# A fused attention, router and expert kernel: the head in parts of two tiles, and GpSimd's inverse deviations for the second routing batch

## The chip, the cores and the metric

One Trainium2 chip; the program runs on 8 cores, each with its own eighth of the output. The metric is the device time of the slowest core in microseconds (us), the median of several executions. TensorE does the matrix products, VectorE and ScalarE work on rows and tiles, GpSimd does small operations and some transfers, and SyncE issues most transfers.

## The reference

For x of 8 x 1024 x 256, xn is x normalised over its last axis. The result is x, plus a linear attention of xn, plus a mixture of experts of xn. Cut to what matters:

```python
xn = _layernorm(x)
# attention: S = lam * S + k v ; o = q . S (16 heads), then rms norm, norm_weight and o_w
# experts:
scores = softmax(xf @ w_gate.T)                       # 8 experts, 4 groups
s = (scores + expert_bias).reshape(N, G, E // G)
group_scores = top_k(s, 2)[0].sum(-1); top_groups = top_k(group_scores, 2)[1]
topk_idx = top_k(masked, 2)[1]; weights = take_along_axis(original, topk_idx)
routed_in = xf[flat_idx] * weights                    # grouped products w1, w3, w2
shared = silu(xf @ sw1.T) * (xf @ sw3.T) @ sw2.T
out = shared.at[flat_idx].add(routed_out)
```

`flat_idx` holds expert numbers (0 to 7), so what is routed goes to eight rows of the output only, and each core makes one of them. For that it needs the router's result for all 8192 tokens.

## The kernel before, in words

Every core holds its own 1024 tokens (`own`, 8 tiles of 128 tokens, loaded in 4 parts of two tiles) and reads the other 7168 tokens with the features on partitions (`xt`, 7 pieces of 1 MB). Each engine has one program written out by hand; an engine waits on semaphores and never changes its order, so the order in the code is the schedule.

**The head.** VectorE makes mean and variance of each part (`layer_norm`, L506 to L512), GpSimd raises the variance to the power -0.5 (`token_scale`, L318), ScalarE and VectorE normalise one tile each into `xn` (L402, L755), TensorE transposes the tiles (`transposes(i)`, L889) and ScalarE copies them to `xnt` (`copy_x`, L366). A `copy_x` takes 512 tokens of one half of the features, so it waits for two parts. Then come the "up" products (`up_part(i, m, n)`, L898: tokens `i`, hidden half `m`, first or second weight `n`). Between these, small products with `ones` (`keep_clock`, L983) fill gaps.

**The middle.** For piece `j`, `route_x(j)` (L910 with `wgx`) and `route_squares(j)` (L910 with `wsq`) sum logits, means and mean squares of all tokens into one PSUM bank; the squares come from ScalarE (`squares(j)`, L374). After pieces 1 to 3 and again after 4 to 7 the bank is copied (`copy_logits`, L386) and transposed (`route_transposes(b)`, L953), and VectorE routes batch `b`: `route_stats` (variance and its inverse root by Newton steps), `route_scale`, an exponential on ScalarE, `route_scores`, `route_groups`, `route_ranks`, `own_part`, `route_places`, `route_rows`, `row_parts`. `row_x` products (L1051) go to `p_s`, the row's hidden values, which GpSimd multiplies (L335, `row_h`); TensorE waits for them at L1059 and L1060.

**The tail.** `o_part(i)` and `d_part(i)` (L960) are the output products of attention and of the shared expert. `p_count` (L1102) sums what was picked; VectorE makes `ends` and then `weights(q)` (`past`, `hot`, `ws`, L834 to L845) for four chunks; TensorE transposes them (`weight_transposes(q)`, L1112); ScalarE copies chunk 0 and VectorE casts chunks 1 to 3 (`copy_weights`, L850); `gather(n)` (L1128), a Silu on ScalarE and `reduce(n)` (L1143) follow for n = 0 to 7. VectorE's order there is `weights(0)`, `weights(1)`, `route_rows(1)`, `row_parts(1)`, cast 1, `weights(2)`, cast 2, `weights(3)`, cast 3.

SyncE's transfers go out in the order own 0, own 1, up weights, own 2, own 3, the 7 pieces; ScalarE's queue loads `small`, `identity`, `x_row` and `consts`.

## Time and profile before

| what | us |
|---|---|
| median of 3 runs (78.52 to 78.74) | 78.61 |
| the profiled execution | 77.89 |
| its span, slowest core (core 7) | 76.1 |
| spans of the 8 cores | 75.0 to 76.1 |

The busy shares of the span are 93% for TensorE, 75% VectorE, 62% ScalarE, 19% GpSimd. The profiled execution took 77.89 us, of which 76.1 us lie between the first and the last instruction of core 7. All numbers of the trace are in us from the start of that span. In a timeline row the first number is the start and the second the time to the last end; matmul records overlap, so the time from one row's start to the next row's start is what TensorE spends. A product in f32 leaves two records, so `x4` is two products.

### The profile page before, as it was taken

How to read it: one execution, taken by the hardware profiler on the slowest of the kernel's cores; microseconds unless marked ns; L12 is line 12 of the kernel's file. 1: busy time of each engine (PE TensorE's matmuls, PEld its weight loads, DVE VectorE, ACT ScalarE, POOL GpSimd, SP SyncE). 2: the span in 40 equal slices, each digit the busy share in tenths (PEclk: the TensorE clock that was granted, in tenths of full speed). 3: DMA queues.
4: the chain of work that ended last, by engine and by line, in shares of the span. 5: the costliest groups of instructions: out<-in, count | busy, mean ns of one | idle time of the engine just before them, and what ended most of it. 6: DMA issues, size and time to landing. Idle time of an engine off the chain costs nothing.

```text
span 76.1 us, 1854 instructions; the slowest of 8 cores (75.0 to 76.1 us)
## 1 busy us (share of the span) xinstructions
PE 70.6 (93%) x720; PEld 46.0 (60%) x720; DVE 57.1 (75%) x192; ACT 47.5 (62%) x70; POOL 14.2 (19%) x34
## 2 busy tenths in 40 slices
PE   3999699999999999999999999999999959999970
PEld 3999475455554343353454888288786737677750
DVE  2065699699999599999999999999969875682210
ACT  0296265579991999976096299936435594769200
POOL 6031535600000003900000205051180040000000
PEclk9999999999999999999999999999999999999999
DMA  0879989999999999959989960019249958033100
GB/s 0 250 142 289 294 266 342 325 353 336 377 299 332 360 351 347 280 185 297 286 181 314 353 194 4 0 26 198 52 78 194 209 213 139 8 138 113 33 0 1
DMA packets 5256, 15.52 MB, mean 204 GB/s; under 512 B 632, under 2 KB 896, under 8 KB 5120
## 3 DMA queue, kind: packets, MB, share of 16 engines
q1 hardware_dynamic: 4216, 13.63, 56.0%
q0 software_dynamic: 576, 1.57, 11.3%
q10 hardware_dynamic: 456, 0.21, 1.2%
q8 instruction: 5, 0.08, 0.5%
q14 instruction: 3, 0.02, 0.1%
HBM read 12.79 MB, written 1.05 MB: 182 GB/s over the span
## 4 chain that ended last, share of the span: by engine, by line
PE 81%; DMA 7%; DVE 5%; POOL 1%; issue 1%; ACT 1%; SPq 1%; DVEq 0%
PE pair L898 20%; PE pair L960 17%; PE pair L910 15%; DMA own<-x_own 7%; PE pair L1143 6%; PE pair L1128 4%; PE pair L1112 3%; PE pair L983 2%; PE pair L1071 2%; PE pair L889 2%; PE pair L1084 2%; PE pair L919 1%; PE pair L953 1%; POOL rstd L318 1%; DVE stats L506 1%; DVE ws_tr_sb L850 1%
## 5 line engine op out<-in xcount | busy, mean ns | idle before, releaser
L898 PE MATMUL pair<-xnt,wup 128*128 128x512 f32 x32 | 16.2, 614 | 0.0
L983 PE MATMUL pair<-ones 128*128 128x128 f32 x48 | 9.1, 354 | 1.3 <-DVE ones_b L750 1.3
L489 ACT ACTIVATE xt<-pair 128x1024 f32<-128x1024 f32 (+1 forms) x9 | 8.1, 929 | 2.9 <-PE pair L1128 2.9
L983 PEld LDWEIGHTS pair<-ones 128*128 128x128 f32 x48 | 8.2, 261 | 1.5 <-DVE ones_b L750 1.3
L960 PE MATMUL pair<-wdn,xn 128*128 128x256 f32 x32 | 8.1, 392 | 0.0
L898 PEld LDWEIGHTS pair<-xnt,wup 128*128 128x128 f32 x32 | 5.2, 189 | 4.5 <-issue 4.2
L374 ACT ACTIVATE sq_b<-xt 128x2048 f32<-128x2048 f32 x4 | 7.6, 1912 | 0.4 <-DMA xt<-x_t 0.4
L960 PE MATMUL pair<-wo,e_sb 128*128 128x256 f32 x32 | 7.7, 384 | 0.0
L910 PE MATMUL pair<-xt,wgx 128*32 128x256 f32 x112 | 7.4, 382 | 0.0
L960 PEld LDWEIGHTS pair<-wdn,xn 128*128 128x128 f32 x32 | 5.7, 189 | 1.7 <-issue 0.8
L960 PEld LDWEIGHTS pair<-wo,e_sb 128*128 128x128 f32 x32 | 5.8, 190 | 0.9 <-issue 0.2
L506 DVE BATCH_NORM_STATS2 stats<-own 128x6 f32<-128x256 f32 x8 | 3.0, 414 | 4.0 <-DMA own<-x_own 4.0
L374 ACT ACTIVATE sq<-xt 128x2048 f32<-128x2048 f32 x3 | 5.6, 1908 | 0.0
L910 PEld LDWEIGHTS pair<-xt,wgx 128*32 128x32 f32 x112 | 3.3, 109 | 3.4 <-issue 1.5
L333 POOL TENSOR_TENSOR rms<-rms,power 128x8 f32<-128x8 f32 x1 | 2.5, 2549 | 15.2 <-DVE rms L554 15.2
L402 ACT ACTIVATE xn<-own,shift,rstd 128x256 f32<-128x256 f32 x5 | 2.9, 596 | 3.2 <-POOL shift L321 3.2
L1143 PE MATMUL pair<-xt,ws 128*32 128x128 f32 x128 | 4.9, 278 | 0.0
L1128 PE MATMUL pair<-a_blk,ws_tr_sb 64*128 64x256 f32 x32 | 3.7, 322 | 0.8 <-DVE ws_tr_sb L850 0.8
L318 POOL TENSOR_TENSOR rstd<-var_eps,power 128x2 f32<-128x2 f32 x4 | 2.9, 721 | 6.0 <-DVE neg_mean L512 6.0
L441 ACT ACTIVATE xt<-pair,rms 128x256 f32<-128x256 f32 x6 | 2.5, 468 | 2.2 <-PE pair L960 2.2
L850 DVE CAST ws_tr_sb<-pair 128x512 fp32r<-128x512 f32 x3 | 2.1, 692 | 2.2 <-PE pair L1112 2.2
L1128 PEld LDWEIGHTS pair<-a_blk,ws_tr_sb 64*128 64x128 f32 x32 | 2.3, 184 | 2.3 <-DVE ws_tr_sb L850 1.0
(190 smaller groups left out, 128.9 us busy)
## 6 DMA issues: line engine op xcount, KB each, us to landing
xt<-x_t SPq DMA_DIRECT2D x7, 1024.0 KB, 17.5
xt<-w SPq DMA_DIRECT2D x4, 512.0 KB, 6.9
own<-x_own SPq DMA_DIRECT2D x4, 256.0 KB, 6.4
sq<-w SPq DMA_DIRECT2D x1, 1024.0 KB, 12.1
own<-xt POOLq DMA_DIRECT2D x2, 512.0 KB, 4.7
out_own<-own SPq DMA_DIRECT2D x4, 256.0 KB
wup<-w_up SPq DMA_DIRECT2D x1, 512.0 KB, 6.9
own<-xt POOLq DMA_DIRECT2D x2, 256.0 KB, 5.1
```

The lines of the kernel that those rows point to most:

```text
L318: G.tensor_tensor(rstd[:, at], var_eps[:, at], power[:, :].to_broadcast([P, OT]), ALU.pow)\
L374: A.activation(sq_of[a][:, :, h * HALF:h * HALF + HALF], xt[:, :, HALF * j:HALF * j + HALF], ACT.Square).then_inc(sq_ready, 1)
L402: A.activation(xn[:, n, :], own[:, n, :], ACT.Identity, bias=shift[:, n:n + 1], scale=rstd[:, n:n + 1]).then_inc(xn_ready[i], 1)
L489: A.activation(s_rows[:, n % ROW_BUFS, part], z[n % 2][:, part], ACT.Silu).then_inc(row_act_ready, 1)
L506: V.bn_stats(stats[:, t, :], own[:, t, :]).then_inc(stat_step, 1)
L850: V.tensor_copy(ws_t[q], p_wst).then_inc(ws_sb, 1)
L898: last = T.matmul(up[i][2 * m + n], wup[:, k, cols], xnt[:, i, k, :], start=(k == 0), stop=(k == KC - 1))
L910: last = T.matmul(to[:, halves, :], w[:, SLOT * slot:SLOT * slot + SLOT], groups[:, c, halves, :], start=(start and j == 0), stop=(stop an ...
L960: last = T.matmul(bank_of[:, t * DIM:(t + 1) * DIM], rows_of(t, k), w[:, k, :], start=(k == 0), stop=(k == KC - 1))
L983: T.matmul(bank[6][:, 0:P], ones[:, :], ones[:, :], start=True, stop=True)
L1128: last = T.matmul(z[n % 2][:, u * TILE + j * DIM:u * TILE + (j + 1) * DIM], ws_t[q][rows_u, at * P:(at + 1) * P], a_blk[rows_u, :, :].rear ...
L1143: last = T.matmul(p_acc[SLOT * c:SLOT * c + SLOT, :], ws[:, 8 * n + j, :], s_rows[:, n % ROW_BUFS, at * HID:(at + 1) * HID], start=(n == 0 ...
```

## The change

- **Head.** `transposes(i)` writes one bank for each part, and `copy_x(i)` copies one part (256 tokens, both halves of the features) and waits for one part only. ScalarE's order becomes: normalise 0, copy 0, normalise 1, copy 1, normalise 2 and 3, copy 2, copy 3, then the row. The up products of the first 512 tokens are split in `early` and `late` (256 tokens each); the up weights come in two loads, the second of them after own 3, followed there by `consts`, which leaves ScalarE's queue. `CLOCK_PRODUCTS` goes from 14 to 12, the fillers after it from 6 to 4. VectorE does parts 2 and 3 ahead of the row, and the first scan ahead of the parameters.
- **Middle.** Half of `up_part(0, 1, 0)` moves behind `route_x(3)`; the products to `p_s` move ahead of `route_transposes(1)`; `up_part(1, 1, 0)` stands whole ahead of `route_squares(5)`.
- **Routing of batch 1.** ScalarE copies mean and mean square of batch 1 to `stat_sb`; GpSimd makes the variance and its power -0.5 (32 values a partition), ahead of `row_h` in its queue. `route_stats(1)` goes; `route_differences` (a maximum and a subtraction) stays on VectorE. The reciprocal of batch 1, `own_part(1)` and `route_places(1)` move behind `weights(1)`.
- **Tail.** `o_part(1)` stands ahead of L1059, `d_part(1)` behind L1060; `p_count` ahead of the transposition of `a_parts`; `o_part(3)` and `d_part(3)` are cut in four pieces and spread between the weight transpositions and the gathers.

TensorE's queue in the head, from the first up product to the first product with `wgx`. Before:

```order
L898 MATMUL pair<-xnt,wup 128x512 [waits xnt_ready,up_in]
L898 MATMUL pair<-xnt,wup 128x512 [waits xnt_ready]
L1004 MATMUL pair<-qk,cst 128x2 [waits setup,cst_in]
L898 MATMUL pair<-xnt,wup 128x512 [waits setup]
L889 MATMUL pair<-ident,xn 128x128 [waits xn_ready2]
L889 MATMUL pair<-ident,xn 128x128 x3
L898 MATMUL pair<-xnt,wup 128x512
L889 MATMUL pair<-ident,xn 128x128 [waits xn_ready3]
L889 MATMUL pair<-ident,xn 128x128 x3
L898 MATMUL pair<-xnt,wup 128x512 [waits setup]
L898 MATMUL pair<-xnt,wup 128x512
```

Now, from the first up product to the transpositions of part 2 (the late halves follow, and parts 2 and 3 between them):

```order
L944 MATMUL pair<-xnt,wup 128x256 [waits xnt_ready,up_in0]
L944 MATMUL pair<-xnt,wup 128x256 x3
L938 MATMUL pair<-ident,xn 128x128 [waits xn_ready1]
L938 MATMUL pair<-ident,xn 128x128 x3
L944 MATMUL pair<-xnt,wup 128x256 [waits up_in1]
L944 MATMUL pair<-xnt,wup 128x256
L944 MATMUL pair<-xnt,wup 128x256 [waits setup]
L944 MATMUL pair<-xnt,wup 128x256
L938 MATMUL pair<-ident,xn 128x128 [waits xn_ready2]
L938 MATMUL pair<-ident,xn 128x128 x3
```

The first four half products now stand ahead of the transpositions of part 1, which had stood, with fillers, ahead of every up product.

GpSimd's queue after its power of `rms`. Before:

```order
L333 TENSOR_TENSOR rms<-rms,power 128x8 [waits ms_read]
L335 TENSOR_TENSOR row_h<-row_act,row_up 64x128 [waits row_silu]
L337 TENSOR_SCALAR row_rms<-row_rms 128x1 [waits row_ht_ready]
L339 TENSOR_TENSOR row_rms<-row_rms,power 128x1 [waits row_rms_ready]
L341 TENSOR_TENSOR row_en<-row_e,row_rms 128x64 [waits row_rms_ready]
```

Now:

```order
L348 TENSOR_TENSOR rms<-rms,power 128x8 [waits ms_read]
L357 TENSOR_TENSOR newton_t<-stat_sb 128x32 [waits stat_copied]
L359 TENSOR_TENSOR half_var<-stat_sb,newton_t 128x32 [waits pow_step]
L361 TENSOR_SCALAR half_var<-half_var 128x32 [waits pow_step]
L363 TENSOR_TENSOR tok_rstd<-half_var,power 128x32 [waits pow_step]
L365 TENSOR_TENSOR row_h<-row_act,row_up 64x128 [waits row_silu]
```

Four operations now stand ahead of the multiplication of the row, the last of them a power of 32 values a partition.

TensorE's queue in the tail, from the transposition of `a_parts` or from `p_count` to the second weight transposition. Before:

```order
L1099 MATMUL pair<-ident,a_parts 128x128 [waits h_ready,a_step,zeros_set]
L1102 MATMUL pair<-picked,ones_b 128x128 [waits picked_ready]
L1102 MATMUL pair<-picked,ones_b 128x128 x3
L960 MATMUL pair<-wo,e_sb 128x256 [waits o_drained]
L960 MATMUL pair<-wo,e_sb 128x256 x3
L1112 MATMUL pair<-ident,ws 128x128 [waits ws_ready]
L1112 MATMUL pair<-ident,ws 128x128 x3
L960 MATMUL pair<-wdn,xn 128x256 [waits d_drained,h_ready]
L960 MATMUL pair<-wdn,xn 128x256
L1128 MATMUL pair<-a_blk,ws_tr_sb 128x256 [waits a_ready,ws_sb]
L1128 MATMUL pair<-a_blk,ws_tr_sb 128x256 x3
```

Now:

```order
L1144 MATMUL pair<-picked,ones_b 128x128 x3
L1150 MATMUL pair<-ident,a_parts 128x128 [waits h_ready,a_step,zeros_set]
L1006 MATMUL pair<-wo,e_sb 128x256 [waits o_drained]
L1006 MATMUL pair<-wo,e_sb 128x256
L1158 MATMUL pair<-ident,ws 128x128 [waits ws_ready]
L1158 MATMUL pair<-ident,ws 128x128 x3
L1006 MATMUL pair<-wo,e_sb 128x256 [waits o_drained]
L1006 MATMUL pair<-wo,e_sb 128x256
L1174 MATMUL pair<-a_blk,ws_tr_sb 128x256 [waits a_ready,ws_sb]
L1174 MATMUL pair<-a_blk,ws_tr_sb 128x256 x3
```

Between `p_count` and the first weight transposition there were four output products and now there are two; the other two stand behind it, and the products of `d_part(3)` have moved one place later each.

The diff, cut to the parts that the order does not show:

```diff
-CLOCK_PRODUCTS = 14
+CLOCK_PRODUCTS = 12
@@ SyncE
             for i in range(OWN_PARTS):
                 if i == 2:
-                    sp.dma_start(wup[:, :, :], w_up.rearrange("p (k n) -> p k n", k=KC)).then_inc(up_in, 16)
+                    load_up(0)
                 sp.dma_start(own[:, OT * i:OT * i + OT, :], x_ov[i]).then_inc(own_in[i], 16)
+            load_up(1)
+            sp.dma_start(cst[:, :], consts).then_inc(cst_in, 16)
@@ ScalarE
             def copy_x(i):
-                for k in range(KC):
-                    act.wait_ge(tp_ready, 2 * i + k + 1)
-                    A.activation(xnt[:, i, k, :], tp[i][k], ACT.Copy).then_inc(xnt_ready, 1)
+                at = OT * P * (i % 2)
+                act.wait_ge(tp_ready, i + 1)
+                A.activation(xnt[:, i // 2, :, at:at + OT * P], tp[i], ACT.Copy).then_inc(xnt_ready, 1)
...
             copy_logits(1)
+            act.wait_ge(lt_ready, 2)
+            A.activation(stat_sb[:, :, :, :], stat_of(1)[:, :, :, EO:STAT], ACT.Copy).then_inc(stat_copied, 1)
             silu(1, 0)
@@ VectorE
+            route_differences()
+            gate_mul(1, 0)
             own_part(0)
             route_places(0)
             route_rows(0)
             row_parts(0)
-            route_stats(1)
             route_scale(1)
-            gate_mul(1, 0)
             gate_mul(1, 1)
...
-            dve.wait_ge(row_ready, 3)
+            dve.wait_ge(row_ready, 2)
             weights(0)
             weights(1)
+            own_part(1)
+            route_places(1)
             route_rows(1)
```

## Rows read from the trace of the kernel before

**Rows 1.** Span and granted clock of the slowest core.

```profile
core 7: 76.1 us, clock 1.000
```

**Rows 2.** Timeline of TensorE, head (start, time, engine, line, out<-in, form, count).

```profile
8.32 0.63 PE L889 MATMUL pair<-ident,xn 128*128 128x128 f32 x4 [0.29 <-DVE xn L755]
...
15.65 1.88 PE L898 MATMUL pair<-xnt,wup 128*128 128x512 f32 x4
17.46 1.07 PE L919 MATMUL pair<-xnt,wgx 128*32 128x256 f32 x16
...
19.21 1.05 PE L910 MATMUL pair<-sq,wsq 128*32 128x256 f32 x16
```

**Rows 3.** Timeline of ScalarE, head and first logits.

```profile
10.16 1.08 ACT L366 ACTIVATE xnt<-pair 128x512 f32<-128x512 f32 x2 [0.53 <-PE pair L889]
...
16.60 1.92 ACT L374 ACTIVATE sq<-xt 128x2048 f32<-128x2048 f32 x1
...
24.67 0.60 ACT L386 ACTIVATE l_sb<-pair 128x512 f32<-128x512 f32 x1 [1.58 <-PE pair L926]
```

**Rows 4.** Timeline of TensorE around the first logits' transpositions.

```profile
23.88 0.63 PE L926 MATMUL pair<-xt,wsq 128*32 128x256 f32 x8
24.45 1.13 PE L898 MATMUL pair<-xnt,wup 128*128 128x512 f32 x2
25.41 0.60 PE L953 MATMUL pair<-ident,l_sb 128*128 128x128 f32 x4
25.84 1.02 PE L898 MATMUL pair<-xnt,wup 128*128 128x512 f32 x2
26.80 1.07 PE L910 MATMUL pair<-xt,wgx 128*32 128x256 f32 x16
```

**Rows 5.** Timeline of TensorE, middle and tail.

```profile
44.09 1.99 PE L960 MATMUL pair<-wdn,xn 128*128 128x256 f32 x8
45.93 1.89 PE L960 MATMUL pair<-wo,e_sb 128*128 128x256 f32 x8
...
56.21 0.39 PE L1102 MATMUL pair<-picked,ones_b 128*128 128x128 bf16 x4
...
58.50 0.66 PE L1112 MATMUL pair<-ident,ws 128*128 128x128 f32 x4
...
60.62 0.65 PE L1112 MATMUL pair<-ident,ws 128*128 128x128 f32 x4
62.06 0.50 PE L1128 MATMUL pair<-a_blk,ws_tr_sb 64*128 64x256 f32 x4 [0.78 <-DVE ws_tr_sb L850]
...
63.46 0.60 PE L1112 MATMUL pair<-ident,ws 128*128 128x128 f32 x4
```

**Rows 6.** The chain that ended last (start, time, piece).

```profile
41.13 0.57 PE pair L1051 x16
```

**Rows 7.** Timeline of VectorE.

```profile
29.63 1.21 DVE L562 TENSOR_TENSOR sq<-sq 128x1024 f32<-128x1024 f32 x1
...
46.04 0.46 DVE L629 TENSOR_TENSOR prob<-prob,tok_rstd 128x288 f32<-128x288 f32 x1
...
54.77 0.42 DVE L719 TENSOR_TENSOR picked<-rank,cst 128x256 bf16<-128x256 bf16 x1
...
61.32 0.69 DVE L850 CAST ws_tr_sb<-pair 128x512 fp32r<-128x512 f32 x1 [0.57 <-PE pair L1112]
...
62.91 0.28 DVE L845 TENSOR_TENSOR ws<-hot,row_wl 128x128 f32<-128x128 f32 x1
```

**Rows 8.** Timeline of GpSimd: powers of 2, 8 and 1 values a partition; the row's product.

```profile
5.10 0.71 POOL L318 TENSOR_TENSOR rstd<-var_eps,power 128x2 f32<-128x2 f32 x1 [3.24 <-DVE neg_mean L512]
...
29.79 2.55 POOL L333 TENSOR_TENSOR rms<-rms,power 128x8 f32<-128x8 f32 x1 [15.24 <-DVE rms L554]
...
42.41 0.45 POOL L335 TENSOR_TENSOR row_h<-row_act,row_up 64x128 f32<-64x128 f32 x1 [10.07 <-ACT row_up L434]
...
46.67 0.57 POOL L339 TENSOR_TENSOR row_rms<-row_rms,power 128x1 f32<-128x1 f32 x1
```

More of the change, by code:

```diff
@@ L333, in _, with by_chunk @@
             G.tensor_tensor(rms[:, :], rms[:, :], power[:, :].to_broadcast([P, OWN_TILES]), ALU.pow).then_inc(rms_ready, 1)
+            tail = slice(CT * BATCHES[1][0], CT * BATCHES[1][1])
+            v, t = half_var[:, tail], newton_t[:, tail]
+            mean, square = stat_sb[:, :, :, 0], stat_sb[:, :, :, 1]
+            def by_chunk(x):
+                return x.rearrange("p (a t) -> p a t", t=CT)
+            pool.wait_ge(stat_copied, 1)
+            G.tensor_tensor(by_chunk(t), mean, mean, ALU.mult).then_inc(pow_step, 1)
+            pool.wait_ge(pow_step, 1)
+            G.tensor_tensor(by_chunk(v), square, by_chunk(t), ALU.subtract).then_inc(pow_step, 1)
+            pool.wait_ge(pow_step, 2)
+            G.tensor_scalar(v, v, LN_EPS, None, ALU.add).then_inc(pow_step, 1)
+            pool.wait_ge(pow_step, 3)
+            G.tensor_tensor(tok_rstd[:, tail], v, power[:, :].to_broadcast([P, 2 * CT]), ALU.pow).then_inc(pow_step, 1)
             pool.wait_ge(row_silu, 2)
@@ L405, in _ @@
             normalize(0, [0])
+            copy_x(0)
             normalize(1, [0])
-            copy_x(0)
+            copy_x(1)
+            normalize(2, range(OT))
+            normalize(3, [0])
+            copy_x(2)
+            copy_x(3)
             act.wait_ge(row_step, 6)
@@ L451, in _ @@
             A.activation(exp_first[:, :], power[:, :], ACT.Exp)
+            drain_d(0)
+            router_exp(1)
+            A.activation(silu_first[:, :], power[:, :], ACT.Silu)
             act.wait_ge(row_h_tr, 1)
@@ L766, in _ @@
             done(V.reciprocal(lam[:, :], lam[:, :]))
+            for k in range(KC):
+                done(V.tensor_tensor(wgx_blocks[:, k, :, 0:EO], wg[:, k, :].unsqueeze(1).to_broadcast([P, SLOTS, EO]),
+                                     top[:, 0:EO].unsqueeze(1).to_broadcast([P, SLOTS, EO]), ALU.subtract))
+            normalize(3, [1])
             dve.wait_ge(row_in, 16)
@@ L1050, in _ @@
                 for c in range(4):
-                    last = T.matmul(p_s[SLOT * c:SLOT * c + SLOT, :], row_x[:, k, :], wup[:, k, c * P:(c + 1) * P],
+                    last = T.matmul(p_s[SLOT * c:SLOT * c + SLOT, :], row_x[:, k, :], wup[:, c % 2, k, c // 2, :],
                                     start=(k == 0), stop=(k == KC - 1))
             last.then_inc(s_ready, 1)
+            route_transposes(1)
+            up_part(1, 1, 1)
             pe.wait_ge(o_scaled, KC)
             o_part(0)
+            pe.wait_ge(down_in, 16)
+            d_part(0)
+            o_part(1)
             pe.wait_ge(row_sq_ready, 1)
@@ L1060, in _ @@
             T.transpose(p_ht, row_h[:, :], ident[0:2 * SLOT, 0:2 * SLOT]).then_inc(row_h_tr, 1)
-            pe.wait_ge(down_in, 16)
-            d_part(0)
-            o_part(1)
+            d_part(1)
             pe.wait_ge(row_ht_ready, 2)
@@ L1074, in _ @@
             last.then_inc(ab_ready, 1)
-            d_part(1)
+            o_part(2)
             pe.wait_ge(ab_copied, 1)
@@ L1146, in reduce @@
                 last.then_inc(reduced, 1)
-            o_part(3)
+            o_part(3, [0])
             weight_transposes(0)
-            d_part(3, [0])
+            o_part(3, [1])
             gather(0)
             gather(1)
+            d_part(3, [0])
             weight_transposes(1)
+            d_part(3, [1])
             for n in range(NTT // 8):
@@ L1213 @@
     shared = {
-        "w_up": rows(np.concatenate([np.asarray(L0_ffn_sw1).T, np.asarray(L0_ffn_sw3).T], axis=1)),
+        "w_up": np.stack([rows(np.concatenate([np.asarray(w).T[:, m * HID:(m + 1) * HID]
+                                               for w in (L0_ffn_sw1, L0_ffn_sw3)], axis=1)) for m in range(2)]),
         "w_down": rows(np.asarray(L0_ffn_sw2).T),
```

147 lines of the change are left out of this document (75 added, 72 removed).

## The prediction

> **What bounds the kernel now.** I read the spans first [rows 1]: 76.1 us on core 7, with the granted clock full through the span. The chain of waits, by engine, then gives TensorE most of the span, and the table of its waits is short. In the timeline TensorE's rows follow one another without a gap from the first up product to the tail [rows 2, 4, 5]; the one long wait behind the head is the 0.78 us ahead of the third gather, where VectorE casts the transposed weights [rows 5]. So the kernel is bound by TensorE's own queue. An edit gains only where it fills a gap in it, and loses wherever a block that covered another engine's answer becomes shorter. I go through the change by that rule. Times are differences of starts on core 7, plus is later. The profiled execution took 77.89 us, 1.8 us more than its span and 0.7 us less than the median of 78.61; I add the difference of the span to both.
>
> **Head.** The transpositions of part 0 start at 8.32, released by VectorE's normalised tile [rows 2]; VectorE's order up to there is unchanged. A copy starts 0.70 after a block of four transpositions (60.62 to 61.32, [rows 5, 7]) and takes 0.60 for 512 values [rows 3], so the first up product can start at 9.7. From there TensorE needs: six groups of half products, of 4 records each, 0.92 a group (a block of 8 records at 256 columns is 1.84, 44.09 to 45.93 [rows 5]; 4 records at 512 columns are 1.81 [rows 2], so that cutting a product in two costs nearly nothing), three blocks of transpositions at 0.43 [rows 4], and 0.14 for `p_qk` (estimate, one product). That is 5.5 + 1.3 + 0.15 = 7.0, and the first product with `wgx` would start at 16.7 to 16.8, where it was 17.46 [rows 2]: a gain of 0.65 there. The fillers that go cost nothing: they stood in gaps.
>
> ScalarE takes that gain back. The copy of part 3 starts 0.70 behind its transpositions (15.4), so at 16.1. It ends at 16.7, and now the row's normalisation stands between it and `squares(1)`. Two activations in a row start 0.5 apart (1.08 for two, [rows 3]), so `squares(1)` starts at 17.1, not at 16.60, and ends 1.92 later [rows 3], at 19.0. TensorE would be at `route_squares(1)` 1.75 behind the first `wgx` product (17.46 to 19.21 [rows 2]), at 18.5. It waits 0.5 and starts at 19.05: **-0.15**. On a core whose own parts land early the end of the span is 1.1 us earlier today (75.0 on the fastest), and there the same working leaves nothing. The second load of up weights is needed at 12.0 only; were it late, the cost would be one to one, and I take 0.
>
> **First logits.** Behind `route_x(3)` comes half of `up_part(0, 1, 0)`: +0.92 and 0.1 for the switch from narrow weights (0.96 for two records where 0.86 is their share of 1.72, [rows 4]), so +1.05. `up_part(0, 1, 1)`, two pieces of 0.96 each [rows 4], becomes two halves of 0.53: -0.86. But the first of these covered ScalarE's copy of the logits: from the end of the mean-square products to the transpositions there pass 0.96 (24.45 to 25.41), of which 0.22 are the way to ScalarE, 0.60 its copy, the rest the way back [rows 3, 4]. Only 0.53 of it is covered now, so TensorE waits 0.43. Sum **+0.6**.
>
> **Middle.** The second half of `up_part(1, 1, 0)` moves ahead: +0.86, and behind `route_squares(7)` the products to `p_s` (0.57, [rows 6]) cover the second copy of the logits instead of it, so that the same 0.97 pass with a new wait of 0.4. The 0.57 and the transposition of `a_parts` (0.11, estimate: a quarter of 0.43) are gone from later places, and 0.2 to 0.3 for switches go, as `up`, `o_part(0)`, `d_part(0)` and `o_part(1)` now follow one another. +0.86 - 0.57 - 0.11 - 0.25 = **-0.05**.
>
> **GpSimd's power.** It stands ahead of `row_h`, for which TensorE waits ahead of L1109. The trace has no power of 32 values. Rows 8 have 0.57 for 1, 0.71 for 2 and 2.55 for 8 [rows 8]. The step from 1 to 2 is 0.14. With it 8 values would take 1.55; the measured 2.55 begins at 29.79, in the middle of VectorE's sum of squares (29.63 to 30.84, [rows 7]), and the surplus of 1.0 is what that sum overlaps. Low end: 0.57 + 31 x 0.14 = 4.9. High end, taking the step from 2 to 8 as it is (0.307): 0.71 + 30 x 0.307 = 9.9. I take 5.0. Let u be the start of `up_part(1, 1, 1)`. The transpositions start at u - 0.43, the copy of the statistics 0.70 later and takes 0.2 to 0.3 (estimate, a tenth of a block's values), GpSimd has them at u + 0.6. Three small operations of some 0.3 with gaps make 1.1, the power 5.0, `row_h` 0.45 [rows 8]: ready at u + 7.3. TensorE is there after 1.72 and three blocks of 1.8, at u + 7.1. A wait of **+0.2** (0 to 0.4). The other user is VectorE's `route_scale(1)`, at u + 6.7. From its start (46.04) to the end of `picked` (55.19) there pass 9.15 [rows 7]; one gate product and the reciprocal leave that stretch (0.9), so `picked` comes at u + 15.0, and TensorE reaches `p_count` at u + 16.4. VectorE has 1.4 to spare: relieving it of the Newton steps gains nothing, since it was not awaited. ScalarE's `row_ht` copies, now behind the exponential and a table load, are just in time as well.
>
> At `p_count` the sum is -0.15 + 0.6 - 0.05 + 0.2 = +0.6, to +0.7 with the roundings.
>
> **Tail.** From `p_count` to the first weight transposition 2.29 pass, VectorE's chain [rows 5]; nothing in it changes. TensorE had blocks of 1.95 for it. Now it has 0.23 + 0.11 + 0.92, and idles 1.0. The other half of `o_part(3)` then lies behind the first transposition, in the open: from the first to the second it was 2.12 (58.50 to 60.62) and will be 2.12 + 0.92 = 3.04. From the second to the third it was 2.84 (60.62 to 63.46), with the 0.78 wait in it. The half of `d_part(3)` now covers that wait, as meant; TensorE alone would be through after 1.9. But VectorE starts the cast 0.70 behind the transpositions, and the weights of chunk 2 end 1.87 behind the start of the cast (61.32 to 63.19, [rows 7]): 0.70 + 1.87 + 0.15 = 2.72. So 2.29 + 3.04 + 2.72 = 8.05 against 7.25: **+0.8**. What follows is paced as before. VectorE's moved work (`own_part(1)` to `row_parts(1)`, some 2.2) fits between `weights(1)` and the cast.
>
> **Sum.** +0.7 + 0.8 = **+1.5**: 79.4 for the profiled execution, span 77.6, and 80.1 for the median.
>
> **The rivals.**
>
> 1. *The covers hold: faster.* TensorE sets the time after the change as it does before. For: it does so through the whole of the profile, and each of my waits is the difference of two chains, right to 0.1 or 0.2 at best. Then the waits of 0.5, 0.43, 0.4 and 0.2 go, and 0.85 ahead of the third weight transposition: 1.5 - 2.4 = -0.9, **77.7**. It decides where ScalarE's copy is back within 0.5 of the last product; the row says 0.96 [rows 4], which speaks against it.
>
> 2. *VectorE holds GpSimd up: slower still.* The 8-value power took 1.0 more than the line through 1 and 2 values, beside a VectorE addition of two operands of 1024 [rows 7, 8]. In the new power's stretch VectorE does the gate product, `own_part(0)` to `row_parts(0)`. If they take as much once more, the wait for `row_h` grows by 1.0: **81.1**. The Trainium skill, GPSIMD Engine Reference, section Specifications, says that GpSimd's SBUF interfaces are shared with VectorE, with contention where a VectorE instruction has two SBUF inputs. By that rule this rival is the plain case; the 2.55 row agrees with it as to the start of an operation. Against it as to the rest: behind the addition VectorE did two more such operations inside the same 2.55, and the row has no surplus left for them.
>
> 3. *The power goes by the step from 2 to 8 values.* 9.9 instead of 5.0 lands on the wait for `row_h` at one to one: +4.9, **85.0**. Against it: then 1 and 2 values should lie 0.3 apart, and they lie 0.14 apart [rows 8].
>
> 4. *The waits are half as long*, because the new order shifts both sides: **78.6**, no change.
>
> **How the numbers follow.** The forecast (79.2 to 81.0) has 0.55, rival 1 0.17, rival 2 0.13, rival 3 0.07, rival 4 0.08. A measurement of this kernel can tell 0.3%, 0.24 us, from no change. Faster: rival 1, 0.17 and a little of rival 4, so 0.18. Same 0.07. Slower 0.75. The range goes from 78.2, within which lie the forecast, rivals 2 and 4, to 81.5; it leaves out rivals 1 and 3.
>
> **What would show each step.** The first `wgx` product near 16.8 on a late core; `squares(1)` near 17.1 and a wait of TensorE on it of about 0.5; two waits of some 0.4 on `l_sb`; the power near 5 us, `row_h` ready within 0.4 of TensorE; `p_count` 0.7 later, an idle 1.0 ahead of the first weight transposition, no wait for the cast ahead of the third gather, and a wait for VectorE's weights ahead of the third transposition. The prediction is wrong if the power is not near 5, if the head gains more than ScalarE takes back, or if the tail's third transposition does not wait.

## The result and the profile after

| what | before | after |
|---|---|---|
| median, us | 78.67 (78.52 to 79.11) | 81.21 (80.25 to 83.57) |
| ratio, 95% interval | | 1.023 [1.013, 1.033] |
| the profiled execution, us | 77.89 | 80.89 |
| its span, slowest core, us | 76.1 | 79.1 |
| busy share of TensorE and GpSimd | 93%, 19% | 89%, 29% |

In some executions one or two cores show a lower granted clock and the time is longer (81.53 and 83.57 of the changed kernel's four, and the one behind the row of e5 below): the medians in us hold these executions too, the ratios leave them out.

The changed kernel is slower: by 1.8 us by the ratio (interval 1.0 to 2.6), and by 2.5 by the stages of the traces below. The forecast was 1.5 us (80.1, range 78.2 to 81.5). The direction and the range held; by the ratio the size is inside the interval, by the stages it is 1.0 us short, and those 1.0 are what the experiments had to find. The spans of the two slowest cores lie 3.0 apart, of which 0.5 is that part 0's transpositions start later on core 6 (8.80 against 8.32).

The span of the slowest core against [rows 1], and the shares of the chain that ended last in the changed kernel:

```profile
core 6: 79.1 us, clock 0.997
```

```profile
PE 54%; POOL 14%; DVE 11%; DMA 7%; ACT 5%; issue 5%; SPq 0%; DVEq 0%; ACTq 0%
PE pair L956 12%; PE pair L1006 10%; PE pair L944 9%; DMA own<-x_own 7%; POOL tok_rstd L363 7%; PE pair L1189 6%; PE pair L1174 4%; POOL row_rstd L343 3%; PE pair L1158 3%; DVE stats L539 3%; PE pair L1118 2%; ACT sq L403 2%; PE pair L1130 2%; POOL rstd L333 2%; PE pair L999 2%
```

The chain now goes through two more powers of GpSimd, L363 and L343. TensorE's timeline on core 6, the rows that answer [rows 2, 4, 5]:

```profile
10.21 1.97 PE L944 MATMUL pair<-xnt,wup 128*128 128x256 f32 x8 [0.33 <-ACT xnt L395]
...
17.25 1.07 PE L965 MATMUL pair<-xnt,wgx 128*32 128x256 f32 x16
...
19.75 1.07 PE L956 MATMUL pair<-sq,wsq 128*32 128x256 f32 x16 [0.57 <-ACT sq L403]
...
26.19 0.70 PE L944 MATMUL pair<-xnt,wup 128*128 128x256 f32 x2
27.07 0.66 PE L999 MATMUL pair<-ident,l_sb 128*128 128x128 f32 x4 [0.17 <-ACT l_sb L415]
...
39.88 0.62 PE L1096 MATMUL pair<-wup,row_x 128*32 128x128 f32 x16
40.83 0.66 PE L999 MATMUL pair<-ident,l_sb 128*128 128x128 f32 x4 [0.33 <-ACT l_sb L415]
41.32 1.88 PE L944 MATMUL pair<-xnt,wup 128*128 128x512 f32 x4
...
46.49 1.89 PE L1006 MATMUL pair<-wo,e_sb 128*128 128x256 f32 x8
49.13 0.58 PE L1109 MATMUL pair<-row_sq,avg 128*128 128x1 f32 x4 [0.76 <-POOL row_h L365]
...
58.40 0.39 PE L1144 MATMUL pair<-picked,ones_b 128*128 128x128 bf16 x4
...
60.69 0.66 PE L1158 MATMUL pair<-ident,ws 128*128 128x128 f32 x4 [0.92 <-DVE ws L891]
...
63.77 0.60 PE L1158 MATMUL pair<-ident,ws 128*128 128x128 f32 x4
64.21 1.03 PE L1006 MATMUL pair<-wdn,xn 128*128 128x256 f32 x4
65.17 0.50 PE L1174 MATMUL pair<-a_blk,ws_tr_sb 64*128 64x256 f32 x4
66.34 0.66 PE L1158 MATMUL pair<-ident,ws 128*128 128x128 f32 x4 [0.67 <-DVE ws L891]
```

Where before one wait stood behind the head, there are now six: for the squares, for both copies of the logits, for `row_h`, and two for VectorE's weights. The wait for the cast ahead of the third gather is gone (65.17). GpSimd's timeline, which answers [rows 8]:

```profile
14.50 2.51 POOL L343 TENSOR_TENSOR row_rstd<-row_var,power 8x1 f32<-8x1 f32 x1 [1.09 <-DVE row_neg L830]
...
41.82 0.24 POOL L357 TENSOR_TENSOR newton_t<-stat_sb 128x32 f32<-128x32 f32 x1 [7.77 <-ACT stat_sb L462]
42.13 0.38 POOL L359 TENSOR_TENSOR half_var<-stat_sb,newton_t 128x32 f32<-128x32 f32 x1
42.61 0.44 POOL L361 TENSOR_SCALAR half_var<-half_var 128x32 f32<-128x32 f32 x1
43.13 5.44 POOL L363 TENSOR_TENSOR tok_rstd<-half_var,power 128x32 f32<-128x32 f32 x1
48.54 0.45 POOL L365 TENSOR_TENSOR row_h<-row_act,row_up 64x128 f32<-64x128 f32 x1
```

The big power took 5.44. The surprise is in the first row: the power of a single value for the row took 2.51. Before, on core 7, it stood ahead of VectorE's work on parts 2 and 3 and took 0.54:

```profile
10.50 0.54 POOL L326 TENSOR_TENSOR row_rstd<-row_var,power 8x1 f32<-8x1 f32 x1 [1.50 <-DVE row_neg L773]
```

VectorE and ScalarE at that place in the changed kernel:

```profile
14.35 2.32 DVE L554 TENSOR_TENSOR_SCAN e_sb<-lam,xnt 128x512 f32<-128x512 f32 x2
```

```profile
16.49 0.60 ACT L395 ACTIVATE xnt<-pair 128x512 f32<-128x512 f32 x1 [0.93 <-PE pair L938]
17.30 0.60 ACT L443 ACTIVATE row_n<-row,row_shift,row_rstd 8x256 f32<-8x256 f32 x1 [0.21 <-POOL row_shift L345]
17.80 1.89 ACT L403 ACTIVATE sq<-xt 128x2048 f32<-128x2048 f32 x1
```

The power starts 0.15 behind the start of the two scans (one row, x2) and ends 0.34 behind their end. ScalarE's `row_n` waits for it, here 0.21, and `squares(1)` stands behind `row_n`. The power takes 2.51 on all eight cores; on three of them (1, 2 and 7) the wait of `row_n` is 0.63 to 1.31. VectorE beside the big power, at the wait for it and in the tail:

```profile
44.29 0.28 DVE L770 TENSOR_TENSOR own_ranks<-rank,own_one_b 128x256 bf16<-128x256 bf16 x1
...
48.68 0.63 DVE L674 TENSOR_TENSOR prob<-prob,tok_rstd 128x288 f32<-128x288 f32 x1 [2.57 <-POOL tok_rstd L363]
...
56.87 0.42 DVE L765 TENSOR_TENSOR picked<-rank,cst 128x256 bf16<-128x256 bf16 x1
58.82 0.29 DVE L899 TENSOR_REDUCE count<-pair 128x8 f32<-128x128 f32 x1 [1.52 <-PE pair L1144]
...
64.41 0.69 DVE L896 CAST ws_tr_sb<-pair 128x512 fp32r<-128x512 f32 x1 [0.43 <-PE pair L1158]
...
66.00 0.28 DVE L891 TENSOR_TENSOR ws<-hot,row_wl 128x128 f32<-128x128 f32 x1
```

VectorE idles 2.57 for the power and is still done with `picked` (57.29) 1.1 ahead of the count's product (58.40); it then idles 1.52. To see what each stage costs, I took the time between the starts of the same rows on each core, and the median over the eight cores. The stages run from part 0's transpositions (T0) to the first product with `wgx` (W), `route_squares(1)` (Q), `route_x(4)` (X), `up_part(1, 1, 1)` (U), the count (C), the second and third weight transposition (t2, t3) and the end of the span (E). All experiments are in it; the sections below give their edits. The last column is the median of the whole, not the sum of medians. Where no edit touches them, these stages agree to 0.1, but for T0-W, which follows the arrival of the tokens. A median hides cores: W-Q of the changed kernel is 2.43 to 2.50 on five cores and 2.93 to 2.99 on the three whose `row_n` waits longest.

| kernel | T0-W | W-Q | Q-X | X-U | U-C | C-t2 | t2-t3 | t3-E | T0-E |
|---|---|---|---|---|---|---|---|---|---|
| before | 9.14 | 1.75 | 7.58 | 12.44 | 16.97 | 4.41 | 2.84 | 12.64 | 67.78 |
| after | 8.44 | 2.50 | 8.33 | 13.23 | 17.10 | 5.38 | 2.57 | 12.72 | 70.29 |
| e1 | 8.44 | 2.43 | 8.33 | 13.23 | 16.12 | 5.38 | 2.57 | 12.67 | 69.20 |
| e2 | 8.44 | 2.50 | 8.33 | 13.23 | 17.09 | 4.41 | 3.23 | 12.64 | 69.89 |
| e3 | 8.44 | 1.75 | 8.47 | 13.23 | 17.08 | 5.39 | 2.57 | 12.69 | 69.63 |
| e4 | 8.45 | 2.50 | 7.87 | 12.45 | 16.97 | 5.38 | 2.57 | 12.69 | 68.89 |
| e5 | 8.44 | 1.75 | 8.30 | 12.45 | 17.52 | 4.41 | 3.23 | 12.65 | 68.77 |
| e6 | 8.44 | 1.75 | 8.30 | 12.45 | 17.52 | 4.42 | 2.40 | 12.69 | 67.97 |
| e7 | 8.43 | 2.51 | 8.33 | 13.23 | 16.68 | 5.38 | 2.57 | 12.67 | 69.84 |
| e9 | 8.43 | 1.75 | 8.03 | 12.45 | 16.97 | 4.64 | 2.40 | 12.68 | 67.35 |
| e10 | 9.14 | 1.75 | 7.58 | 12.44 | 16.97 | 4.42 | 2.39 | 12.70 | 67.36 |
| e11 | 8.44 | 1.75 | 8.31 | 13.23 | 17.09 | 5.38 | 2.57 | 12.67 | 69.46 |

### The profile page after: what moved, and what is told of

It reads as the page before. It is cut to its first block, busy times and chain, and to the rows that moved or that the text cites. A ratio compares the mean times of both kernels' runs of the same rounds, so it can differ in the third digit from the quotient of the medians.

```text
span 79.1 us, 1864 instructions; the slowest of 8 cores (77.2 to 79.1 us)
## 1 busy us (share of the span) xinstructions
PE 70.5 (89%) x728; PEld 48.1 (61%) x728; DVE 55.0 (70%) x180; ACT 47.6 (60%) x71; POOL 23.0 (29%) x38
## 4 chain that ended last, share of the span: by engine, by line
PE 54%; POOL 14%; DVE 11%; DMA 7%; ACT 5%; issue 5%; SPq 0%; DVEq 0%; ACTq 0%
PE pair L956 12%; PE pair L1006 10%; PE pair L944 9%; DMA own<-x_own 7%; POOL tok_rstd L363 7%; PE pair L1189 6%; PE pair L1174 4%; POOL row_rstd L343 3%; PE pair L1158 3%; DVE stats L539 3%; PE pair L1118 2%; ACT sq L403 2%; PE pair L1130 2%; POOL rstd L333 2%; PE pair L999 2%
## 5 line engine op out<-in xcount | busy, mean ns | idle before, releaser
L944 PE MATMUL pair<-xnt,wup 128*128 128x256 f32 (+1 forms) x48 | 16.3, 464 | 0.3 <-ACT xnt L395 0.3
L944 PEld LDWEIGHTS pair<-xnt,wup 128*128 128x128 f32 x48 | 8.2, 190 | 4.9 <-issue 4.5
L1029 PE MATMUL pair<-ones 128*128 128x128 f32 x40 | 8.2, 373 | 1.3 <-DVE ones_b L798 1.3
L1029 PEld LDWEIGHTS pair<-ones 128*128 128x128 f32 x40 | 7.3, 275 | 1.5 <-DVE ones_b L798 1.3
L395 ACT ACTIVATE xnt<-pair 128x512 f32<-128x512 f32 x4 | 2.4, 597 | 5.3 <-PE pair L938 5.3
L363 POOL TENSOR_TENSOR tok_rstd<-half_var,power 128x32 f32<-128x32 f32 x1 | 5.4, 5441 | 0.1
L1158 PE MATMUL pair<-ident,ws 128*128 128x128 f32 x16 | 2.6, 283 | 1.6 <-DVE ws L891 1.6
L1189 PEld LDWEIGHTS pair<-xt,ws 128*32 128x32 f32 x128 | 3.1, 109 | 1.1 <-ACT xt L522 0.4
```

Source lines behind the costliest of these rows:

```text
L363: G.tensor_tensor(tok_rstd[:, tail], v, power[:, :].to_broadcast([P, 2 * CT]), ALU.pow).then_inc(pow_step, 1)
L944: last = T.matmul(up[i][2 * m + n][:, tokens], wup[:, m, k, n, :], xnt[:, i, k, tokens], start=(k == 0), stop=(k == KC - 1))
L1029: T.matmul(bank[6][:, 0:P], ones[:, :], ones[:, :], start=True, stop=True)
L1158: last = T.transpose(p_wst[:, j * P:(j + 1) * P], ws[:, t:t + 4, :].rearrange("p t r -> p (t r)"), ident)
L1189: last = T.matmul(p_acc[SLOT * c:SLOT * c + SLOT, :], ws[:, 8 * n + j, :], s_rows[:, n % ROW_BUFS, at * HID:(at + 1) * HID], start=(n == 0 ...
```

## The experiments

The time of one execution outside the span varies by more than most of these edits are worth, so each edit is judged by its stage in the table, and the ratio (to the kernel before, measured on the same chip) stands beside it. By the ratios alone none of e1 to e4, e7 and e11 can be told from the changed kernel, since all their intervals overlap its 1.013 to 1.033; what is said of them rests on the stages, one trace of eight cores each. e1 to e4 each undo one part of the change.

**e1: the Newton steps of batch 1 on VectorE again.**

```diff
-            G.tensor_tensor(tok_rstd[:, tail], v, power[:, :].to_broadcast([P, 2 * CT]), ALU.pow)
+            route_stats(1)
             route_scale(1)
```

The three operations ahead of the power, ScalarE's copy to `stat_sb` and `route_differences` go with it.

> The changed kernel, but batch 1 gets its inverse deviations from VectorE's Newton steps again; head, middle and tail stay as changed. In the changed kernel TensorE waits 0.8 to 0.9 us for row_h (L1109), behind the 5.44 us power. Theory 1 (each wait of TensorE costs its own length): that wait goes and the time falls by 0.85 us, half-way to nothing else; VectorE's picked comes 1.2 us later against the rest but still ahead of the count. Theory 2 (the power alone made the kernel slower, since VectorE's routing of batch 1 hangs on it): the time falls by all of the 2.5 us, back to the kernel before. Theory 3 (VectorE is the next bound): the wait for row_h turns into one for picked and the time falls by less than 0.3 us.

Measured: 79.64 us, ratio 1.0175 [1.0106, 1.0244]. The trace gives 1.09 less than the changed kernel, 0.98 of it between U and C. The power costs about 1.0, not the 0.2 of the prediction.

**e2: `o_part(3)` whole ahead of the first weight transposition, `d_part(3)` as before.**

```diff
-            o_part(3, [0])
+            o_part(3)
             weight_transposes(0)
-            o_part(3, [1])
```

> The changed kernel with the order of o_part(3), d_part(3), weight transpositions and gathers as before; all else as changed. Theory 1: from the count to the third weight transposition 7.25 us pass again and not 7.94, so -0.7 us. Theory 2 (the power is the cause): 0. A rival for the tail alone, that its loss is VectorE's later own_part(1) and route_rows(1) ahead of the cast and not TensorE's order: then the wait ahead of the third transposition stays and the gain is under 0.2 us.

Measured: 80.25 us, ratio 1.0268 [1.0195, 1.0341]; the trace gives 0.40 less. C-t2 falls by 0.97, as expected, but t2-t3 grows by 0.66. On core 6 `row_parts(1)` ends at 62.04 and the cast follows on it without a pause at 62.22, 1.1 behind the start of the second transposition (61.12), where the cast of before comes 0.70 behind it; the third gather starts only at 62.95. `own_part(1)` to `row_parts(1)`, which the change had moved behind `weights(1)`, now holds the cast up. Here the rival was partly right. The new place of `own_part(1)` by itself costs 0.39 against the kernel before (count to third transposition, 7.64 against 7.25); with the new spread of the tail's products it is 0.70. The new spread by itself was not tried.

**e3: the row behind `squares(1)`.**

```diff
+            squares(1)
             act.wait_ge(row_step, 6)
             A.activation(row_n[:, :], row[:, :], ACT.Identity, ...)
-            squares(1)
```

> The changed kernel with the row's normalisation on ScalarE moved behind squares(1); all else as changed. GpSimd's power for the row took 2.5 us there and squares(1) stood behind it. Theory 1: squares(1) starts 0.8 us earlier (17.0 on the profiled core's scale), TensorE's wait of 0.6 us ahead of route_squares(1) goes, and all later work is 0.6 us earlier: -0.6 us. Theory 2: 0. A rival: route_squares(2) takes the wait over, since squares(2) is not earlier by more than 0.2 us: -0.2 us.

Measured: 80.76 us, ratio 1.0231 [1.0143, 1.0320]; the trace gives 0.66 less, with W-Q 1.75 as before and Q-X 0.14 longer. The ratio alone, that of the changed kernel, would not have shown the gain.

**e4: the up products around both copies of the logits as long as before.**

```diff
-            up_part(0, 1, 0, tokens=late)
             route_squares(3)
             route_mean_squares()
-            up_part(0, 1, 1, [0], tokens=late)
+            up_part(0, 1, 0, tokens=late)
             route_transposes(0)
...
-            up_part(1, 1, 0)
+            up_part(1, 1, 0, [0])
...
+            up_part(1, 1, 0, [1])
+            route_transposes(1)
+            up_part(1, 1, 1)
             (the products to p_s)
-            route_transposes(1)
-            up_part(1, 1, 1)
```

ScalarE's `copy_logits(0)` also goes ahead of `silu(0, 1)`, whose products now stand behind the mean squares.

> The changed kernel with full covers for the two copies of the logits: the late half of up_part(0, 1, 0) stands between the mean squares and the first transpositions, and the second half of up_part(1, 1, 0) between the last squares and the second transpositions, with the products to p_s behind up_part(1, 1, 1) as before. Theory 1: the two waits on l_sb (0.17 and 0.33 us at the matmuls, 0.5 in all) go, and the work is the same: -0.5 us, a little of which the later p_s may take back. Theory 2: 0, since the wait for row_h only grows by what TensorE arrives earlier: that rival is strong here, for GpSimd's chain hangs on the second transpositions. If those come 0.4 us earlier against everything, row_h comes earlier as well and the gain stays.

Measured: 79.32 us, ratio 1.0167 [1.0079, 1.0254]. The trace gives 1.40 less, far more than the 0.5 expected: -0.46 in Q-X, -0.78 in X-U and -0.13 in U-C. The 0.57 of products to `p_s` moved from X-U into U-C, and yet U-C did not grow: TensorE does them now while GpSimd is at its power, and the wait for `row_h` is gone on seven of the eight cores (on core 4 it is 0.53). On core 0:

```profile
47.53 0.58 PE L1109 MATMUL pair<-row_sq,avg 128*128 128x1 f32 x4
```

So e1 and e4 take away the same wait by two ways, and their gains can't be added. e5 tests that.

**e5: all four undone.** What stays is the head, `own_part(1)` behind `weights(1)`, and the new order of the output products and of ScalarE's copies between `up_part(1, 1, 1)` and the count.

> The four edits undone at once: the Newton steps of batch 1 on VectorE, the whole o_part(3) ahead of the first weight transposition, squares(1) ahead of the row, and the order of the up products of before around both copies of the logits. What stays is the head in parts of two tiles, the two loads, and own_part(1) to row_parts(1) behind weights(1). Theory (the costs overlap, since the 0.57 us of p_s products and the wait on GpSimd's row_h stood in for one another): the stages are those of before, with the head shorter by 0.6 (first up product to squares(1): 10.2 against 10.8) and the stretch from the second to the third weight transposition longer by 0.4 (3.23 against 2.84): 0.2 us less than before, ratio 0.997. Rival (the four gains add up): 1.09 + 0.40 + 0.66 + 1.40 = 3.5 us less than the changed kernel, 1.0 less than before, ratio 0.987.

Measured: 79.61 us, ratio 1.0124 [1.0075, 1.0173]; the trace gives 0.99 more than before. The gains do not add up (1.5 instead of 3.5 less than the changed kernel), so the rival falls. But the theory missed too: it had 0.2 less than before. Two stages hold the surplus: Q-X has 8.30 instead of 7.58 and U-C 17.52 instead of 16.97. They are the same in e6, whose rows show both.

**e6: e5, with `own_part(1)` ahead of the count again, and a new order of the tail.**

```diff
-            copy_weights(1)
             weights(2)
+            copy_weights(1)
...
+                if n == 0:
+                    d_part(3, [1])
                 if n + 2 < NTT // 8:
                     gather(n + 2)
-                if n == 0:
-                    d_part(3, [1])
```

> The one before (all but the head undone), with own_part(1), route_places(1) and the reciprocal back ahead of the count, weights(2) ahead of VectorE's first cast, and the second half of d_part(3) ahead of the third gather. Theory (VectorE's chain cast, weights(2) sets the third weight transposition): it is taken apart, so from the second to the third transposition TensorE alone counts, 0.66 + 0.92 + 0.5 = 2.1 where before has 2.84; with the head's 0.6 that is 1.3 less than before, ratio 0.983. Rival (the tail is bound by the Silu and the gathers behind it, so what the third transposition gains is waited for later): only the head's 0.6 is left, ratio 0.992.

Measured: 78.70 us, ratio 1.0053 [1.0022, 1.0085]; the trace gives 0.19 more than before. t2-t3 is 2.40, less than the 2.84 of before and more than the 2.1 expected, since a wait of 0.46 for the cast is left. t3-E did not grow, so the rival falls. TensorE's waits in it, on core 2:

```profile
22.39 1.07 PE L941 MATMUL pair<-sq_b,wsq 128*32 128x256 f32 x16 [0.34 <-ACT sq_b L395]
...
49.52 1.92 PE L1103 MATMUL pair<-xt,row_x 128*32 128x512 f32 x16 [0.59 <-ACT row_rms L480]
...
62.54 0.50 PE L1159 MATMUL pair<-a_blk,ws_tr_sb 64*128 64x256 f32 x4 [0.46 <-DVE ws_tr_sb L883]
```

The first is what became of the head's gain: TensorE comes earlier to `squares(3)`, and ScalarE, which now has `row_n` among its squares, is not there. The second: the change also moved ScalarE's `row_ht` and `row_rms` copies behind `router_exp(1)` and a table load.

**e7: `row_h` on VectorE, in its idle time ahead of `route_scale(1)`.**

```diff
+            dve.wait_ge(row_silu, 2)
+            V.tensor_tensor(row_h[:, :], row_act[:, :], row_up[:, :], ALU.mult).then_inc(row_prod, 1)
             route_scale(1)
```

> The changed kernel with one instruction moved: row_h is multiplied by VectorE, ahead of route_scale(1), where VectorE idles for the power, and no longer by GpSimd behind the power. Theory (of the 1.0 us that undoing the power gave, all is TensorE's wait for row_h): the wait of 0.8 at L1109 goes, from up_part(1, 1, 1) to the count 16.1 to 16.3 pass where 17.1 passed, total 0.8 to 1.0 less than the changed kernel (ratio to before about 1.012). Rival (the power also delays what VectorE picks, and the count waits for that): the stretch stays at 17.1 or loses 0.3 at most.

Measured: 80.27 us, ratio 1.0238 [1.0177, 1.0299]. U-C falls to 16.68, by 0.42, half of what the theory wanted. The wait at L1109 is gone and another has come, one block later:

```profile
49.97 1.92 PE L1118 MATMUL pair<-xt,row_x 128*32 128x512 f32 x16 [0.52 <-ACT row_rms L488]
```

ScalarE's copies stand behind the exponential, the exponential behind VectorE's `route_scale(1)`, and that behind the power. So of the 0.98 of e1, 0.42 are the direct wait for `row_h` with the next wait behind it, and the rest is that next wait, for the same power.

**e8: powers of GpSimd by themselves.** The kernel before, with powers of 2.0 into a tile that nothing reads.

```diff
+            for at, n in ((0, 1), (1, 2), (3, 8), (11, 32)):
+                last = probe(at, n)
...
             G.memset(ws[:, :, 3 * E:SLOT], 0.0).then_inc(zeros_set, 1)
+            for i in range(14):
+                probe(43 + i, 1)
```

> The kernel before, with powers on GpSimd that nothing reads: at the very start, of 1, 2, 8 and 32 values a partition, while VectorE is held back; and 14 powers of one value in a row behind the memset of ws, beside VectorE's scans and squares. The times of the program mean nothing, the durations of the powers do. Theory (time by values is a line, and VectorE's work beside it adds to it): alone 0.57, 0.71, 1.55 and 4.9; beside VectorE's scan of two operands and its products a power of one value takes 1 to 2.5, alone 0.57. Rival (the price of a value is what the row of 8 shows): 8 values take 2.55 alone too, and 32 about 5 or more; then the 2.51 of the one-value power beside the scan in the changed kernel needs another reason.

The groups of that line by form (busy us and mean ns of one behind the first bar), and the first of them, alone, in the timeline:

```profile
L301 POOL TENSOR_TENSOR probe_out<-probe_in,power 128x32 f32<-128x32 f32 x1 | 5.4, 5403 | 0.0
L301 POOL TENSOR_TENSOR probe_out<-probe_in,power 128x8 f32<-128x8 f32 x1 | 1.6, 1638 | 0.0
L301 POOL TENSOR_TENSOR probe_out<-probe_in,power 128x2 f32<-128x2 f32 x1 | 0.7, 697 | 0.0
```

```profile
1.09 0.56 POOL L301 TENSOR_TENSOR probe_out<-probe_in,power 128x1 f32<-128x1 f32 x1
```

While VectorE is held back, 2, 8 and 32 values take 0.70, 1.64 and 5.40: a line of 0.157 a value ((5.403 - 1.638) / 24, and the same from 2 to 8). The 2.55 of the 8-value power [rows 8] had 0.9 on top of that. Then powers of one value beside VectorE's scan:

```profile
19.61 0.54 POOL L301 TENSOR_TENSOR probe_out<-probe_in,power 128x1 f32<-128x1 f32 x1
...
21.68 1.51 POOL L301 TENSOR_TENSOR probe_out<-probe_in,power 128x1 f32<-128x1 f32 x1
...
23.17 1.14 POOL L301 TENSOR_TENSOR probe_out<-probe_in,power 128x1 f32<-128x1 f32 x1
```

```profile
24.80 1.10 POOL L301 TENSOR_TENSOR probe_out<-probe_in,power 128x1 f32<-128x1 f32 x1
...
25.87 1.20 POOL L301 TENSOR_TENSOR probe_out<-probe_in,power 128x1 f32<-128x1 f32 x1
```

```profile
21.63 2.33 DVE L535 TENSOR_TENSOR_SCAN e_sb<-lam,xnt 128x512 f32<-128x512 f32 x2
24.27 2.46 DVE L535 TENSOR_TENSOR_SCAN e_sb<-lam,e_sb,xnt 128x512 f32<-128x512 f32 x2 [0.30 <-ACT xnt L380]
```

The same instruction takes 0.54 while VectorE idles, and 1.10 to 1.51 when it starts while a scan runs. The four scans end at 22.85, 23.97, 25.55 and 26.73, and these four powers end at 23.19, 24.31, 25.90 and 27.07: each 0.34 or 0.35 behind a scan. One more power started together with the third scan, at 24.28, and took 0.54. The 8-value row of before fits this: its power, started inside VectorE's addition, ended at 32.34, and an estimate from these rows is 32.28: the addition's end, 30.84, plus the 1.64 alone, less the 0.20 by which the four delayed powers end earlier than 0.54 behind their scan. So the price of the row's power hangs on what VectorE has begun beside it, and e11 below shows the same from the other side. That the changed kernel's power ended behind the second of two scans (14.50 + 2.51 against 14.35 + 2.32) and the first of these behind the first of two is not explained.

The Trainium skill, GPSIMD Engine Reference, section Specifications, puts such contention down, among others, to VectorE instructions with two SBUF inputs; the scan, of `lam` and `xnt`, is one, and with that rule this trace agrees. The Trainium skill's page SBUF — State Buffer, section Who interferes with whom, adds that the two share one pair of ports by an exclusive lock, held by whichever comes first for the whole instruction. That each delayed power ends 0.34 behind a scan agrees with such a lock on VectorE's side. On GpSimd's side the trace of the changed kernel does not: inside the 32-value power (43.13 to 48.57) VectorE multiplied two SBUF tiles, L770, in 0.28 at 44.29, as fast as before without a power beside it (0.28 at 41.09, core 7). Nor did that power lose: 5.44 beside VectorE's gate product and the short operations of batch 0, 5.40 alone.

**e9: e6, with the row and `row_ht` back in their places.** The row's statistics ahead of `layer_norm(2)`, its power ahead of `token_scale(2)`, `row_n` in ScalarE's idle time ahead of the copy of part 1; `row_ht` ahead of the exponential, and TensorE's blocks around it as before.

```diff
             normalize(1, [0])
+            act.wait_ge(row_step, 6)
+            A.activation(row_n[:, :], row[:, :], ACT.Identity, ...)
             copy_x(1)
...
+            act.wait_ge(row_h_tr, 1)
+            A.activation(row_ht[:, :, :], ...)
+            A.activation(row_rms[:, :], p_ms_row, ACT.Copy)
             drain_d(0)
             router_exp(1)
```

> The kernel of the head and the early weights(2), with two more edits undone: ScalarE's row_ht copies ahead of the exponential and its table loads again, with TensorE's order around them as before; and the row's statistics on VectorE ahead of layer_norm(2), its power and row_n in ScalarE's idle 2.1 us ahead of the copy of part 1, so that it stands behind no squares(j). Theory (those two ate the head's gain: TensorE waits 0.58 on row_rms and 0.34 on squares(3) in the kernel before this one): from up_part(1, 1, 1) to the count 16.97 again instead of 17.52; from the first wgx product to route_x(4) 9.3 to 9.6 instead of 10.05; in all 0.9 to 1.2 less than that kernel, 0.7 to 1.0 less than before, ratio 0.988 to 0.991. Rival (squares(3) waits for the third piece's transfer, which comes when it comes, as on one core of the runs with the head): the count's 0.55 is gained and nothing at the squares, ratio 0.995 to 0.999.

Measured: 77.43 us against 78.49, ratio 0.9857 [0.9803, 0.9912]: faster than both kernels. The trace gives 0.43 less than before; the rest of the 1.1 lies ahead of T0 or outside the span, and is not explained. U-C is 16.97 again. Q-X is 8.03, between theory and rival, since on four of the eight cores the third piece now comes too late, and on the others ScalarE goes through its squares without a pause and is late itself. On core 6, ScalarE ahead of `squares(3)`, and TensorE:

```profile
20.72 1.91 ACT L395 ACTIVATE sq_b<-xt 128x2048 f32<-128x2048 f32 x1 [0.85 <-DMA xt<-x_t]
```

```profile
22.68 1.07 PE L941 MATMUL pair<-sq_b,wsq 128*32 128x256 f32 x16 [0.87 <-ACT sq_b L395]
...
58.42 0.66 PE L1143 MATMUL pair<-ident,ws 128*128 128x128 f32 x4 [0.36 <-DVE ws L878]
```

C-t2 grew by 0.23: TensorE reaches the count before VectorE has done with `route_places(1)`. So the 0.71 that the head saves in T0-W goes to a transfer, to ScalarE's squares (Q-X +0.45) and to VectorE's ranks (C-t2 +0.23).

**e10: the kernel before, with the new tail of e6 alone.** The edit is the one shown for e6.

> The kernel before, with nothing of the change but an edit of its own: weights(2) ahead of VectorE's first cast, and the second half of d_part(3) ahead of the third gather. Theory (the chain cast, weights(2) set the third weight transposition): from the second to the third 2.4 instead of 2.84, everything else as before, 0.44 less, ratio 0.994. Rival (the gathers and Silus behind it set the end): the 12.64 from the third transposition to the end grow by the same 0.4, ratio 1.000.

Measured: 77.73 us against 78.49, ratio 0.9898 [0.9841, 0.9955]; t2-t3 2.39, everything else as before, the wait ahead of the third gather 0.44 instead of 0.78; T0-E gives 0.42 less than before. T0-E is that of e9 to 0.01, and the intervals of the two overlap: with the head or without it, the time can't be told apart.

**e11: the changed kernel with the row alone put back.**

```diff
             normalize(1, [1])
+            dve.wait_ge(row_in, 16)
+            V.bn_stats(row_stats[:, :], row[:, :]).then_inc(row_step, 1)
...
             layer_norm(2)
```

> The changed kernel with the row alone put back to where it was: its statistics on VectorE ahead of layer_norm(2), the power ahead of token_scale(2), row_n on ScalarE between the parts. Theory (row_n ahead of squares(1) costs 0.5, and the power beside the scan, 2.51 instead of 0.54, puts squares(1) off further on the cores where it is late): from the first wgx product to squares(1) 1.75 instead of 2.50, and the power takes 0.54 again; then to route_x(4) 8.33 instead of the 8.47 that it was with row_n behind squares(1); 0.75 to 0.9 less than the changed kernel, ratio to before about 1.012. Rival (transfers or ScalarE's later squares take it back): under 0.4 less.

Measured: 79.47 us, ratio 1.0141 [1.0073, 1.0209]; the trace gives 0.83 less than the changed kernel. W-Q is 1.75, and the power of one value takes 0.54 again:

```profile
9.60 0.54 POOL L341 TENSOR_TENSOR row_rstd<-row_var,power 8x1 f32<-8x1 f32 x1 [1.09 <-DVE row_neg L818]
```

## Why the prediction was right or wrong

The frame was right: an edit gains only in a gap of TensorE's queue and loses where a cover becomes shorter. Rival 1, that the covers hold, is out by six waits. The steps, forecast against the table:

- **Head up to the first `wgx` product: right.** -0.65 forecast, 9.14 to 8.44 measured, -0.70; 7.0 from the first up product, 7.04 measured.
- **The wait for `squares(1)`: right in kind, 0.25 too small.** 0.5 forecast, W-Q +0.75. `row_n` ahead of the squares was counted; that its power would run beside the scan and take 2.51 was not. The step left unpriced was moving GpSimd's power of one value under VectorE's scan, though the change shows both moves. The row at 17.30 has `row_n` waiting 0.21 for it, and up to 1.31 on other cores; e11 takes this wait and `row_n`'s own 0.5 away together.
- **First logits: +0.6 forecast, Q-X +0.75.** The mechanism is that of the prediction: in e11 the squares are early again and Q-X is still 8.31, so the new order makes all of it. e4 takes only 0.46 back, since with the old covers TensorE comes to `squares(3)` ahead of ScalarE (22.48 to 23.59 on core 0, 1.11, where such a block takes 0.87).
- **Middle, X-U: right.** +0.86 forecast, +0.79 measured, with the wait for the second copy (39.88 to 40.83 is 0.95, forecast 0.97).
- **GpSimd's power: the step that failed.** The sum had -0.73 for U-C (0.57 and 0.11 gone, 0.25 for switches, +0.2 for the wait); measured is +0.13. Counted from U (41.32): the power started at 1.8 (forecast 1.7), took 5.44 (5.0), `row_h` was ready at 7.67 (7.3), and TensorE stood there at 7.05 (7.1). The term that was mis-sized is the wait of 0.2. It is 0.76 in the row: 0.44 more from the price of a value, taken as 0.14 and really 0.157 (e8), and 0.14 for the way from GpSimd to TensorE, which the sum left out. From start to start it is 0.9 (46.49 to 49.13 are 2.64, where such a block takes 1.73), and the switches gave 0.1 and not 0.25. And "ScalarE's `row_ht` copies are just in time as well" hid a second wait on the same power: without `row_h` it still costs 0.5 (e7). The two together are the 0.98 of e1.
- **VectorE has time to spare: right.** 1.4 forecast, 1.1 measured from the end of `picked` to the count (57.29 to 58.40). The 16.4 behind u at which TensorE was to be there does not come out of the prediction's own terms, which give 16.97 - 0.73 = 16.24, so 1.2 to spare; measured is 17.08.
- **Tail: +0.8 forecast, +0.70 measured** (C-t2 +0.97, t2-t3 -0.27). 3.04 forecast for the second transposition, 3.08 in the rows; 2.72 for the third, 2.57; an idle 1.0 ahead of the first, 0.92. The forecast bound, VectorE's weights behind the cast, is what L1158 waits for at 66.34.
- **Rival 2 was right about the mechanism and wrong about the place.** VectorE did hold GpSimd up, but at the row's power, by 2.0 there and 0.21 to 1.31 on ScalarE's path, and not at the big one (5.44 against 5.40 alone). That its 81.1 lies next to the 81.21 of the table is chance: its way was another, and by the ratio the time is 80.5. **Rival 3**, 0.307 a value, falls by e8. **Rival 4**, the waits half as long, has a slip: half of 2.4 off the forecast of +1.5 is +0.3, so 78.9 and not 78.6.
- **The surplus of the 8-value row** was taken as 1.0; it is 0.9. The high end of the power's range, 9.9, came from that disturbed row, and e8 removes it.

By stages the forecast was short by 0.86 in U-C, 0.25 at `squares(1)`, 0.15 at the first logits and 0.08 behind t3, and long by 0.1 in the tail, 0.07 in X-U and 0.05 in the head: together 1.1 of the table's 2.5. The prediction's own stages add up to 1.4, and roundings made 1.5 of them.

What stays open: the parts give 1.09 (power), 0.40 (tail), 0.66 (row) and 1.40 (covers) when undone alone, and 1.5 together. That power and covers share one wait is shown by e4, and what came next by e5 to e9; the other pairs were not tried. Whether e9 beats e10 is not settled.
